# Recurrent layers with two sets of split weights, the copy of y placed before uchi, and a last product on eight PSUM banks

### What does this kernel compute?

```python
# x: tokens (8, 256); D = 192, 4 layers, fp32
def _block(x, g, bt, Wi, bi, cw, cb, wd, bd_, wB, bB_, wC, bC_, wo, bo):
    h = _layernorm(x, g, bt)
    uv = h @ Wi.T + bi
    u, v = (uv[..., :D], uv[..., D:])
    uc = _dwconv_causal(u, cw, cb)                  # 4 taps
    delta = jax.nn.softplus(uc @ wd.T + bd_)
    Bm = uc @ wB.T + bB_
    Cm = uc @ wC.T + bC_
    y = _selective_scan(uc, delta, Bm, Cm)          # h = h * exp(-delta) + uc * Bm; y = sum(h * Cm)
    y = y * jax.nn.sigmoid(v)
    return x + (y @ wo.T + bo)

x = embedding[tokens] + pos_enc[:S][None]
for l in range(L):
    x = _block(x, ln_g[l], ln_b[l], Win[l], ...)
h = x
h = h + _L0_attn_ref(_layernorm(h, axis=-1), ...)   # gated linear attention
h = h + _L0_ffn_ref(_layernorm(h, axis=-1), ...)    # soft mixture of 32 experts; its last line:
#   out = jnp.einsum('bGPd,bGgP->bGgd', out2, comb1)
```

### What was edited?

The weights' tiles get a second set, which lies over tiles of the attention that are not in use yet; layer l uses set l % 2. ScalarE makes the high halves of `u` and `z` for the next layer in the third step of a layer (c == 2) and that of `o` in the fourth; before, it made `u` in the fourth step and `z` and `o` in the first two steps of the next layer. The low halves of `z` and `o` move from GpSimd to VectorE. On ScalarE the copy of `y` goes ahead of that of `uchi`. On GpSimd `nm` goes ahead of `rs`. In the mixture the last two stores to `oall` move from GpSimd's queue to ScalarE's, and the last products go two token tiles to a bank over all eight banks, so that none of them waits for a bank.

The diff (a few lines that only pick the set are left out):

```diff
@@ -96,8 +96,8 @@
         bout = sb("bout", [P, D])
         widths = (("u", 2 * D), ("z", 3 * D), ("o", D))
         wst = {k: sb("wst_" + k, [P, H2, n]) for k, n in widths}
-        whi = {k: sb("whi_" + k, [P, H2, n], F32R) for k, n in widths}
-        wlo = {k: sb("wlo_" + k, [P, H2, n], F32R) for k, n in widths}
+        whi = {k: [sb("whi_" + k, [P, H2, n], F32R)] for k, n in widths}
+        wlo = {k: [sb("wlo_" + k, [P, H2, n], F32R)] for k, n in widths}
         u = sb("u", [P, 2, H2, BPC, KC - 1 + S])
         squares = sb("squares", [P, D])
...
         keep["attention_at"] = at[0]
         AW = 2 * P + 2 * D
+        second = {"o": at[0]}
         awst = sb("awst", [P, H2, AW])
...
@@ -122,14 +123,15 @@
         agb = sb("agb", [P, H2, 2])
         mask = sb("mask", [P, 3, P])
         lim = sb("lim", [P, BPC, 1 + S])
-        eqk = sb("eqk", [P, 2, CH])
         spare = sb("spare", [P, 1])
         fg = sb("fg", [P, 2, BPC, 1 + S])
+        second["z"] = at[0]
+        eqk = sb("eqk", [P, 2, CH])
         cum = sb("cum", [P, BPC, 1 + S])
         qk = sb("qk", [P, CH])
+        ast = sb("ast", [P, BPC, 3, P])
         qp = sb("qp", [P, 2, CH])
         kp = sb("kp", [P, 2, CH])
-        ast = sb("ast", [P, BPC, 3, P])
         vs = sb("vs", [P, 2, TPC, D + 2])
         den = sb("den", [P, TPC])
...
@@ -142,9 +144,16 @@
         mv2 = sb("mv2", [P, TPC, 2])
         xn2 = sb("xn2", [P, TPC, D])
         h2f = sb("h2f", [P, H2, CH])
+        second["u"] = at[0]
         h2hi = sb("h2hi", [P, H2, CH], F32R)
         h2lo = sb("h2lo", [P, CH], F32R)
         assert at[0] <= 229368
+        top = at[0]
+        for k, n in widths:
+            at[0] = second[k]
+            whi[k].append(sb(f"whi_{k}1", [P, H2, n], F32R))
+            wlo[k].append(sb(f"wlo_{k}1", [P, H2, n], F32R))
+            assert at[0] <= {"u": top, "z": second["z"] + 4 * (2 * CH + BPC * (1 + S) + CH + BPC * 3 * P), "o": second["o"] + 4 * H2 * AW}[k]
 
         MM, TP, OP = keep["MM"], keep["TP"], keep["OP"]
@@ -210,16 +219,17 @@
             ub = pc[:, l, 0, UB:UB + 3]
             return dv.tensor_tensor(ub, MM[3][:, 8:11], ub, ALU.add)
 
-        def low_w(e, k, l):
-
+        def low_w(dv, k, l):
+
+            hi, lo = whi[k][l % 2], wlo[k][l % 2]
             if k != "u":
-                e.wait_ge(s["ac_w" + k], l + 1)
-                e.tensor_tensor(wlo[k][:], wst[k][:], whi[k][:].bitcast(F32), ALU.subtract).then_inc(s["lo_w" + k], 1)
+                dv.wait_ge(s["ac_w" + k], l + 1)
+                dv.tensor_tensor(lo[:], wst[k][:], hi[:].bitcast(F32), ALU.subtract).then_inc(s["lo_w" + k], 1)
             else:
                 for h in range(H2):
-                    e.wait_ge(s["ac_wu"], 2 * l + h + 1)
-                    r = e.scalar_tensor_tensor(out=wlo[k][:, h, :], in0=wst[k][:, h, :], scalar=pc[:, l, h, G_:G_ + 1],
-                                               in1=whi[k][:, h, :].bitcast(F32), op0=ALU.mult, op1=ALU.subtract)
+                    dv.wait_ge(s["ac_wu"], 2 * l + h + 1)
+                    r = dv.scalar_tensor_tensor(out=lo[:, h, :], in0=wst[k][:, h, :], scalar=pc[:, l, h, G_:G_ + 1],
+                                                in1=hi[:, h, :].bitcast(F32), op0=ALU.mult, op1=ALU.subtract)
                 r.then_inc(s["lo_wu"], 1)
 
@@ -252,8 +262,8 @@
                     pl.wait_ge(s["pl_nb"], j)
                 pl.tensor_scalar(ve[:], mv[:, :, 1], EPS, None, ALU.add).then_inc(s["pl_ch"], 1)
                 pl.wait_ge(s["pl_ch"], j + 2)
+                pl.tensor_scalar(nm[:], mv[:, :, 0], -1.0, None, ALU.mult).then_inc(s["pl_rs"], 1)
                 pl.tensor_tensor(rs[:, j % 2, :], ve[:], mhalf[:, 0:TPC], ALU.pow).then_inc(s["pl_rs"], 1)
-                pl.tensor_scalar(nm[:], mv[:, :, 0], -1.0, None, ALU.mult).then_inc(s["pl_rs"], 1)
                 pl.wait_ge(s["pl_rs"], 2 * j + 2)
                 pl.tensor_tensor(nb[:, j % 2, :], nm[:], rs[:, j % 2, :], ALU.mult).then_inc(s["pl_nb"], 1)
@@ -322,8 +332,6 @@
                 pl.wait_ge(s["dw_b"], 16 * (i // NC + 1))
                 xx = X[:, TPC * c:TPC * (c + 1), :]
                 pl.tensor_tensor(xx, xx, bout[:].unsqueeze(1).broadcast_to([P, TPC, D]), ALU.add).then_inc(s["bou"], 1)
-                if l >= 1 and c < 2:
-                    low_w(pl, "zo"[c], l)
             def clamp(a):
 
@@ -403,15 +411,17 @@
         def act_w(ac, k, l):
 
             ac.wait_ge(s["dw_" + k], 16 * (l + 1))
-            if l:
-                last = {"u": ("pe_v", NC * l), "z": ("pe_c", 2 * NC * l),
-                        "o": ("pe_o", 2 * NC * l)}[k]
-                ac.wait_ge(s[last[0]], last[1])
+            if l >= 2:
+                if k == "u":
+                    ac.wait_ge(s["pe_v"], NC * (l - 1))
+                else:
+                    ac.wait_ge(s["pe_c" if k == "z" else "pe_o"], 2 * NC * (l - 1))
+            hi = whi[k][l % 2]
             if k != "u":
-                ac.copy(whi[k][:], wst[k][:]).then_inc(s["ac_w" + k], 1)
+                ac.copy(hi[:], wst[k][:]).then_inc(s["ac_w" + k], 1)
             else:
                 for h in range(H2):
-                    ac.activation(whi[k][:, h, :], wst[k][:, h, :], ACT.Identity, scale=pc[:, l, h, G_:G_ + 1]).then_inc(s["ac_wu"], 1)
+                    ac.activation(hi[:, h, :], wst[k][:, h, :], ACT.Identity, scale=pc[:, l, h, G_:G_ + 1]).then_inc(s["ac_wu"], 1)
 
         def act_exps(ac, a):
@@ -531,13 +541,6 @@
                     if i >= 3:
                         ac.wait_ge(s["pe_o"], 2 * (i - 2))
                     ac.copy(sghi[:, i % 3], sig[:]).then_inc(s["ac_sghi"], 1)
-                if i < STEPS:
-                    ac.wait_ge(s["dv_conv"], 6 * (i + 1))
-                    if i >= 2:
-                        ac.wait_ge(s["pe_c"], 2 * (i - 1))
-                    ac.copy(uchi[:, p], uc[:, p]).then_inc(s["ac_uchi"], 1)
-                if c == 3 and l + 1 < LAYERS:
-                    act_w(ac, "u", l + 1)
                 if i == STEPS + 1:
                     ac.wait_ge(s["pl_ac"], 11)
                     act_exps(ac, 0)
@@ -547,6 +550,11 @@
                     if k >= 1:
                         ac.wait_ge(s["dv_x"], TPC * k)
                     ac.copy(y[:], MM[3][:, 0:TPC]).then_inc(s["ac_y"], 1)
+                if i < STEPS:
+                    ac.wait_ge(s["dv_conv"], 6 * (i + 1))
+                    if i >= 2:
+                        ac.wait_ge(s["pe_c"], 2 * (i - 1))
+                    ac.copy(uchi[:, p], uc[:, p]).then_inc(s["ac_uchi"], 1)
                 if i == STEPS + 1:
                     act_exps(ac, 1)
                 if 1 <= i <= STEPS:
@@ -558,17 +566,17 @@
                         r = slice(P - PH[h], P)
                         ac.activation(dec[0:PH[h], h, :, 1:], MM[0 if h else 3][r, :].rearrange("p (b s) -> p b s", b=BPC),
                                       ACT.Sigmoid, bias=pc[r, k // NC, h, BD:BD + 1], scale=-1.0).then_inc(s["ac_dec"], 1)
+                if c == 2 and l + 1 < LAYERS:
+                    act_w(ac, "u", l + 1)
+                    act_w(ac, "z", l + 1)
+                if c == 3 and l + 1 < LAYERS:
+                    act_w(ac, "o", l + 1)
                 if i <= STEPS:
                     act_ln(ac, i + 2)
                 if i == 0:
                     ac.wait_ge(s["pe_ph"], 2)
                     for h in range(H2):
                         ac.copy(phihi[:, h, :], MM[3][:, h * NS:(h + 1) * NS]).then_inc(s["ac_phi"], 1)
-                if 0 < l < LAYERS:
-                    if c == 0:
-                        act_w(ac, "z", l)
-                    if c == 1:
-                        act_w(ac, "o", l)
 
 
@@ -814,8 +822,6 @@
                                                 in1=xx, op0=ALU.mult, op1=ALU.add).then_inc(s["dv_x"], 1)
                 if i:
                     dve_ln(dv, i + 2)
-                if c == 3 and l + 1 < LAYERS:
-                    low_w(dv, "u", l + 1)
                 if 1 <= i <= STEPS:
                     k = i - 1
                     if k == 0:
@@ -845,6 +851,12 @@
                                                 in0=MM[2 + h][r, :].rearrange("p (b s) -> p b s", b=BPC),
                                                 scalar=pc[r, k // NC, h, BCM:BCM + 1], in1=hs[r, h, :, 1:],
                                                 op0=ALU.add, op1=ALU.mult).then_inc(s["dv_hc"], 1)
+                if c == 2 and l + 1 < LAYERS:
+                    low_w(dv, "u", l + 1)
+                if c == 3 and l + 1 < LAYERS:
+                    low_w(dv, "z", l + 1)
+                if c == 0 and 1 <= l < LAYERS:
+                    low_w(dv, "o", l)
                 if i == 0:
                     dv.wait_ge(s["ac_phi"], 2)
@@ -903,14 +915,15 @@
                     pe.wait_ge(s["dv_hlo"], 2 * (i + 1))
                     pe.wait_ge(s["lo_wu"], l + 1)
                     x = (hhi[:, p], hlo[:, p], ALL)
+                    wu = whi["u"][l % 2], wlo["u"][l % 2]
```

(32 more changed lines are left out.)

### What did one profiled run look like?

How to read it: one execution, slowest core, us unless ns; L and a number is a source line. 1 busy time by engine, 2 the same in 40 slices (tenths; PEclk the granted TensorE clock), 3 DMA queues, 4 the chain that set the end, 5 groups by cost and what they waited for, 6 DMA issues and landing times.

```text
span 740.6 us, 11310 instructions
## 1 busy us (share of the span) xinstructions
PE 633.0 (85%) x3966; PEld 536.9 (73%) x3966; DVE 456.4 (62%) x1061; ACT 373.8 (50%) x944; POOL 291.6 (39%) x294
## 2 busy tenths in 40 slices
PE   1469998999899989798777777787998999999995
PEld 1358776878687868688666676556776799999992
DVE  5697897798879798557664664444666233233333
ACT  1775656566657666236655787353565232222220
POOL 6886576556745665534644221121000011111110
PEclk9977998999999989689997999996999799999998
DMA  6600000000000000000000200244100399999952
GB/s 121 165 0 1 1 28 32 12 2 27 32 12 7 1 0 1 1 0 1 1 1 0 65 1 1 64 129 181 53 2 1 115 278 326 307 330 300 326 172 97
DMA packets 24024, 59.20 MB, mean 80 GB/s; under 512 B 5664, under 2 KB 12960, under 8 KB 23968
## 3 DMA queue, kind: packets, MB, share of 16 engines
q1 hardware_dynamic: 19616, 53.70, 22.4%
q0 software_dynamic: 4352, 4.77, 3.3%
HBM read 53.70 MB, written 1.57 MB: 75 GB/s over the span
## 4 chain that ended last, share of the span: by engine, by line
PE 54%; DVE 14%; ACT 12%; POOL 10%; issue 8%; DMA 2%; SPq 0%; ACTq 0%; POOLq 0%; DVEq 0%
PE mm L175 12%; PE mm L1735 8%; PE op L1753 6%; DVE uc L789 5%; PE mm L1741 5%; PE op L175 4%; PE op L1721 2%; PE mm L929 2%; PE op L1723 2%; DVE sl2T L1570 1%; ACT uc L518 1%; ACT xn L385 1%; ACT u L514 1%; POOL rs L255 1%; PE mm L1703 1%
## 5 line engine op out<-in xcount | busy, mean ns | idle before, releaser
L1364 POOL DMA_DIRECT2D oall<-osb x32 | 22.2, 693 | 192.9 <-DVE osb L1583 191.0
L789 DVE SCALAR_TENSOR_TENSOR uc<-u,pc,uc 128x512 f32<-128x512 f32 (+1 forms) x96 | 82.5, 873 | 19.1 <-ACT uc L518 16.8
L1591 DVE SCALAR_TENSOR_TENSOR ac<-mm,b1b,gl 128x128 f32<-128x128 f32 x128 | 36.1, 344 | 91.3 <-ACT gl L1461 91.3
L1461 ACT ACTIVATE gl<-mm,b1b 128x128 f32<-128x128 f32 x128 | 36.5, 368 | 97.7 <-PE mm L1741 97.7
L175 PE MATMUL mm<-uchi,whi_z 128*128 128x512 f32 (+1 forms) x160 | 72.2, 451 | 13.6 <-ACT y L549 9.3
L175 PE MATMUL mm<-uchi,wlo_z 128*128 128x512 f32 (+1 forms) x160 | 69.0, 431 | 0.0
L385 ACT ACTIVATE xn<-X,nb,rs 128x192 f32<-128x192 f32 x80 | 37.3, 538 | 59.2 <-POOL nb L258 59.1
L1735 PE MATMUL mm<-sl2T,w1b 128*128 128x128 f32 x512 | 63.9, 279 | 1.5 <-DVE sl2T L1570 1.5
L1735 PEld LDWEIGHTS mm<-sl2T,w1b 128*128 128x128 f32 x512 | 62.6, 196 | 2.0 <-DVE sl2T L1570 1.9
L296 POOL TENSOR_TENSOR sglo<-sig,sghi 128x512 fp32r<-128x512 f32 x16 | 21.0, 1311 | 76.3 <-ACT sghi L533 76.2
L1753 PE MATMUL op<-w2b,ac 128*128 128x192 f32 x256 | 50.2, 339 | 0.4 <-DVE ac L1591 0.4
(11 more groups left out here) (273 smaller groups left out, 1679.8 us busy)
## 6 DMA issues: line engine op xcount, KB each, us to landing
w1b<-w SPq DMA_DIRECT2D x32, 768.0 KB, 8.5
w2b<-w SPq DMA_DIRECT2D x32, 384.0 KB, 4.9
wsl<-wsl SPq DMA_DIRECT2D x8, 576.0 KB, 4.3
b2b<-b SPq DMA_DIRECT2D x32, 96.0 KB, 6.7
oall<-osb POOLq DMA_DIRECT2D x32, 96.0 KB, 7.3
wst_z<-wz SPq DMA_DIRECT2D x4, 576.0 KB, 4.8
wst_u<-wu SPq DMA_DIRECT2D x4, 384.0 KB, 3.6
out<-X SPq DMA_DIRECT2D x8, 192.0 KB, 1.9
```

The lines of the kernel that those rows point to most:

```text
L789: dv.scalar_tensor_tensor(out=o, in0=u[r, p, h, :, k:k + S], scalar=pc[r, l, h, W1 + k - 1:W1 + k], in1=o, op0=ALU.mult, op1=ALU.add).then ...
L1461: ac.activation(gl[:, n % 2, c, :], MM[2 * (n % 2) + 1][:, c * P:(c + 1) * P], ACT.Gelu_apprx_tanh, bias=b1b[:, k, HID // P + c:HID // P + ...
L1591: dv.scalar_tensor_tensor(out=ac2[:, n % 2, c, :], in0=MM[2 * (n % 2)][:, c * P:(c + 1) * P], scalar=b1b[:, k, c:c + 1], in1=gl[:, n % 2, ...
```

### How fast was the old version?

| | us |
|---|---|
| time before, median of 3 runs | 743.71 (742.99 to 743.89) |
| the profiled execution's own time | 742.32 |
| its span in the profile | 740.6 |
| TensorE (PE) busy in the span | 633.0 (85%) |
| VectorE (DVE) busy | 456.4 (62%) |
| ScalarE (ACT) busy | 373.8 (50%) |
| GpSimd (POOL) busy | 291.6 (39%) |

### What was expected?

TensorE, nearly dense, and the loop from ScalarE through GpSimd back to ScalarE were taken to compete for a recurrent step of about 17 us. Savings of 9 - 1 + 2 + 2 = 12 us gave 732 us, range 723 to 739.

### Did it help?

New time over old: 1.0098, so slower.

The changed kernel took 750.58 us (median of 4 runs; 743.8 us before, in the same series): a ratio of 1.0098, 95% interval 1.0064 to 1.0132. It is slower by about 7.3 us (0.98% of 743.8), where 12 us less were predicted. The profiled execution took 749.91 us, its span 748.2 us.

The account below looks back on a forecast made before the run.

Parts of the forecast that it names:

- The end: After the recurrent layers: last stores by ScalarE's queue save 2 us, last products on eight banks about 2 us.
- The layer boundaries: Second step of a layer: `whi_z` leaves and `y` is released sooner, 3 us at each of three boundaries, 9 us.
- The wait of `y`: Recurrent layers, ScalarE: `y` now waits for TensorE in front of `uchi`, 1 us lost again.
- strongest rival: `y` ahead of `uchi` costs its wait in most of 14 steps, 0.5 to 1 us each, about 749 us; slower 0.05.
- The low halves on VectorE: Recurrent layers: the low halves moved to VectorE fall largely into idle time; no term in the sum.

### Why was the prediction wrong?

The main cause of the outcome: the copy of `y` was put ahead of `uchi` (the high half of the convolution's output, which GpSimd waits for) on ScalarE, and the low halves of the `z` and `o` weights on VectorE, and together they lengthen the loop that sets the step time of the recurrent layers. The kernel went from 743.8 to 750.58 us (ratio 1.0098, 1.0064 to 1.0132). With `y` alone back behind `uchi` it came back to 0.999 of the time before, with the low halves alone back on GpSimd (still made a layer ahead) to 1.0007. The end of the kernel, changed alone, took 0.9943; so the recurrent layers lost 1.56%, 11.6 us, and with either part undone 3.5 and 4.8 us of that are still lost (1.0047 and 1.0064 by the ratios, uncertain by 3 us each).

**The end: 2 us from the last stores and 2 us from eight banks predicted, 4.2 us measured with the end alone changed.** Right in size. The last transfer ends 2.9 us behind the last expert's output (`osb`) when ScalarE issues it, 4.7 us before; no row ahead of the change gave that price, so the first 2 us were a guess that came out. The last products with their adds take 7.6 us instead of 10.6, since TensorE and VectorE no longer take turns.

**The layer boundaries: 9 us credited, none found.** This is the step that failed first. The credit, 3 us for each of three boundaries, came from one place, the second step of a layer: `whi_z`, the high half of the `z` weights, leaves it, and `y`, which stood behind a `uchi` that waited for VectorE's convolution, goes ahead, so that TensorE no longer waits for `y`. That wait did vanish (9.3 us in all before). But the three second steps took 52.8 us after and 53.2 before, and the four third steps 71.7 and 70.1. With `y` early in that step alone the time was the same (0.999) as with `y` late in every step: with the rest of the change in place, `uchi` no longer waited for the convolution there, and TensorE's wait for a late `y` was 0.19 us. The sum took a wait that the change removes for time that it wins; the loop from ScalarE over GpSimd and back became longer (226.8 us over 13 steps before, 237.8 after). Most of that, 7.9 us, lies in the fourth steps of the layers (49.4 us before, 57.3 after), and there neither undoing helps much (57.7 with `y` back, 56.0 with the low halves back). With the low half of the `u` weights back at its old place they took 50.3 us, but the first steps grew from 55.9 to 61.8, and the kernel stayed at 1.0061 (1.0027 to 1.0096): making weights a layer ahead moved the boundary's cost to another step. This is read from one trace of each kernel.

**The wait of `y`: 1 us predicted, 8.0 us measured in the changed kernel (some 3 us either way).** The prediction named the mechanism as its strongest rival (`uchi` held up in most steps, about 749 us), gave it little weight and, in the sum, counted one step's wait. `y` waited for TensorE in 13 steps, 32.7 us in all, and `uchi` ended 17.4 us later in sum over 13 steps; GpSimd, which had other work, absorbed 10.3 of that, and less waiting for VectorE took 3.8 more. In the kernel before, the same move costs only 2.7 us (ratio 1.0036). That the rival's 749 us lay so near is in part luck: it left out the low halves.

**The low halves on VectorE "fall largely into idle time": wrong, 6.8 us (some 3 us either way).** VectorE was idle there (behind `wlo_z` it waited 3.41 us for ScalarE); GpSimd wasn't. In two of three boundaries `nb`, the last of GpSimd's short instructions ahead of the normalized tokens `xn`, took 1.66 us instead of 0.20 because it ended with VectorE's `wlo_z` (97.55 and 97.49 us). Before, GpSimd began `wlo_z` in the second step, while VectorE waited 3.28 us for ScalarE. The Trainium skill, "SBUF — State Buffer", section "SBUF: two separate sides", says that a VectorE instruction with two inputs in SBUF and a GpSimd instruction that reads SBUF need the same pair of memory ports, which is an exclusive lock held for a whole instruction, and that the one that comes second blocks. The traces agree: a `nm` of 0.23 us takes 2.22 us and ends with the scan, and where GpSimd's add came 0.03 us first, it was the scan that took 3.96 us instead of 2.30.

**How the two parts act on each other** is read from the traces and was not isolated by a run. (That 8.0 + 6.8 us are more than the 11.6 that were lost shows nothing by itself: the excess is within the intervals.) A late `nb` makes TensorE wait for `xn` (10 times, 26.5 us; before 2 times, 17.1 us; with `y` alone back still 10 times, 26.8 us); after a wait of 2.01 us its clock is at the lower level for most of a step (mean 0.55 of full speed from 99 to 111 us, 1.00 before), the output matmuls take 4.51 us instead of 2.41, and the sums come late. With `y` ahead of `uchi`, late sums delay GpSimd and so the next `nb`: the circle closes. With `y` back this return path is gone. With the low halves back on GpSimd, GpSimd's short instructions are stretched as much in sum (43.8 us over 13 steps, 40.4 in the changed kernel) and TensorE waits for `xn` even more often (12 times, 27.5 us), but no step has both the scan and `wlo_z` in front of `nb`: TensorE's longest wait for `xn` from 60 to 300 us is 1.3 us instead of 2.0, and the clock stays up. So it is the long wait with the slow stretch behind it that goes along with the loss, and not the sum of the stretches. From 60 to 300 us the mean granted clock was 0.94 before, 0.89 in the changed kernel, 0.98 with the low halves back and 0.93 with `y` back:

```profile
60.00:300.00 240.00, 227.57 (x1202) 188.33 (x1201) 202.03 (x357) 153.77 (x250) 148.22 (x130) 0.94 0.04 12
```

```profile
60.00:300.00 240.00, 228.99 (x1136) 190.78 (x1135) 189.91 (x342) 144.34 (x237) 130.74 (x120) 0.89 0.04 12
```

```profile
60.00:300.00 240.00, 221.19 (x1193) 181.02 (x1192) 196.54 (x346) 151.83 (x249) 149.43 (x128) 0.98 0.04 12
```

(That stretch before, after, and with the low halves back; behind length and busy time of TensorE, its weight loads, VectorE, ScalarE and GpSimd come the clock, the share of the transfers and GB/s.)

**What fell on the way.** That the order of scan and `nb` is the cause in itself: with VectorE's scan made to wait for `nb` in every step, `nb` was never stretched and the kernel took 776 us (ratio 1.0423), because the scan then stood behind GpSimd's add. And that taking back more gives more: with `y`, the low halves of `z` and `o` and the place of `wlo_u` all undone, the ratio was 0.998 (0.9932 to 1.0028), where the end's 4.2 us alone would give 0.994. Whether the second set with its early high halves costs 2 to 3 us of its own, or nothing, is open within that interval; that it wins the 9 us is excluded. The order of `nm` and `rs` was undone in no run.

### What carries over to other kernels?

A wait that vanishes is worth only what the next loop leaves of it: before crediting one, go round the other loops through the same step and see how long they are. An instruction put ahead of another in an engine's order passes its own wait on, so look at what the one behind feeds. And idle time of VectorE is not free while GpSimd is at work on the path: ask which of GpSimd's instructions a moved one will meet, and what waits for it.

### What did the runs show of the hardware?

- VectorE's scan and GpSimd's instructions take turns, and the order of start decides who pays: scan first, `nm` takes 2.22 us instead of 0.23; add to `X` first by 0.03 us, the scan takes 3.96 us instead of 2.30. So a tenth of a microsecond decides which of the two engines loses 1.7 to 2.0 us. Not every pair does this: `rs` took 1.03 us beside VectorE's `hc`, which reads one of its two tiles from PSUM, as it did with VectorE idle (1.03).
- TensorE's mean granted clock from 60 to 300 us was 0.89, 0.93, 0.94 and 0.98 in four kernels that do the same products with other waits; behind a wait of 2.01 us 20 matmuls took 4.51 us, 2.41 in other steps.
- Steps of one kernel came in lengths of 16.0 to 18.5 us before and 16.5 to 20.0 us after, and the same kernel before ran from 740.0 to 749.6 us on one chip; effects under 0.3% could not be told apart here.
